# Leading steps, weight setup and who makes the low parts, in an attention and feed-forward kernel on one core

**Profile.** The page is one execution under the profiler, slowest core; times in us unless marked ns, Lnnn a source line. Parts: engine busy times, 40 slices in busy tenths (PEclk is TensorE's granted clock), DMA queues, the critical chain, the costliest instruction groups (busy, mean ns, idle before and its releaser), DMA issues.

```text
span 1367.1 us, 26049 instructions
## 1 busy us (share of the span) xinstructions
PE 1228.1 (90%) x7302; PEld 603.8 (44%) x7302; DVE 1110.2 (81%) x2190; ACT 761.2 (56%) x1593; POOL 1037.7 (76%) x966
## 2 busy tenths in 40 slices
PE   0345558999999999999999999999999999999997
PEld 0123334444444444444444444444444444444442
DVE  7998775888888888888888888888888888876553
ACT  1458875556656555555565555665655556553221
POOL 3659995888888888888888888888788878765552
PEclk9995667999999999999999999999999999999999
DMA  9816753666566656565566665566665576663222
GB/s 315 303 56 143 175 116 76 122 130 133 124 133 133 129 127 135 129 134 129 127 127 128 132 128 128 129 136 136 129 134 127 125 123 136 128 123 82 62 55 54
DMA packets 467286, 177.40 MB, mean 130 GB/s; under 512 B 431904, under 2 KB 436384, under 8 KB 466208
## 3 DMA queue, kind: packets, MB, share of 16 engines
q1 hardware_dynamic: 467232, 176.77, 58.0%
HBM read 55.05 MB, written 16.78 MB: 53 GB/s over the span
## 4 chain that ended last, share of the span: by engine, by line
PE 68%; POOL 9%; DVE 7%; issue 6%; ACT 4%; DMA 2%; SPq 2%; POOLq 0%; DVEq 0%; ACTq 0%
PE bk_gate L626 7%; PE bk_gate L627 7%; PE bk_gate L628 7%; PE bk_acc L626 7%; PE bk_up L628 7%; PE bk_up L627 7%; PE bk_up L626 7%; PE bk_acc L627 7%; PE bk_acc L628 7%; PE bk_row L626 2%; PE bk_row L627 2%; PE bk_row L628 2%; PE bk_s L600 2%; POOL area L821 2%; DVE area L1116 1%
## 5 line engine op out<-in xcount | busy, mean ns | idle before, releaser
L686 ACT ACTIVATE bk_ht<-area 128x512 f32<-128x512 f32 x128 | 77.0, 602 | 290.2 <-POOL area L836 290.2
L826 POOL TENSOR_TENSOR area<-area 128x512 f16<-128x512 f32 x128 | 148.2, 1158 | 102.1 <-ACT area L715 102.1
L821 POOL TENSOR_TENSOR area<-area 128x512 f32<-128x512 f32 x128 | 135.5, 1059 | 109.2 <-DVE area L977 109.1
L626 PE MATMUL bk_acc<-down_t,area 128*128 128x512 f16 x512 | 195.1, 381 | 6.3 <-DMA area<-area 6.2
L626 PE MATMUL bk_gate<-gate_t,area 128*128 128x512 f16 x512 | 194.8, 380 | 1.8 <-DVE area L995 0.7
L628 PE MATMUL bk_acc<-down_t,area 128*128 128x512 f16 x512 | 195.1, 381 | 0.0
L627 PE MATMUL bk_acc<-down_t,area 128*128 128x512 f16 x512 | 195.1, 381 | 0.0
L627 PE MATMUL bk_gate<-gate_t,area 128*128 128x512 f16 x512 | 194.6, 380 | 0.0
L628 PE MATMUL bk_gate<-gate_t,area 128*128 128x512 f16 x512 | 194.6, 380 | 0.0
L627 PE MATMUL bk_up<-up_t,area 128*128 128x512 f16 x512 | 194.0, 379 | 0.0
L626 PE MATMUL bk_up<-up_t,area 128*128 128x512 f16 x512 | 194.0, 379 | 0.0
(11 more groups left out here) (180 smaller groups left out, 2765.9 us busy)
## 6 DMA issues: line engine op xcount, KB each, us to landing
area<-in_x_dram SPq DMA_DIRECT2D x64, 256.0 KB, 2.8
area<-area SPq DMA_TRANSPOSE x576, 3.1
x_scratch<-area SPq DMA_DIRECT2D x32, 256.0 KB, 2.2
area<-x_scratch SPq DMA_DIRECT2D x32, 256.0 KB, 3.0
out_dram<-area SPq DMA_DIRECT2D x32, 256.0 KB, 2.2
gate_t<-in_L_ffn_gate_w_dram SPq DMA_DIRECT2D x4, 1024.0 KB, 10.3
up_t<-in_L_ffn_up_w_dram SPq DMA_DIRECT2D x1, 4096.0 KB, 17.4
down_t<-in_L_ffn_down_w_dram SPq DMA_DIRECT2D x1, 4096.0 KB, 18.9
```

Of the source, the lines that this page charges most:

```text
L626: pe.matmul(dst, lhs_hi, rhs_hi, start=start, stop=False)
L821: nc.gpsimd.tensor_tensor(blocks(hd), blocks(yq[(c - 1) % 2]), spread(hm[(c - 1) % 2], NB), ALU.mult).then_inc(hd_ready, 1)
L826: nc.gpsimd.tensor_tensor(hdp[:, 1, :], hd, hdp[:, 0, :], ALU.subtract).then_inc(hlo_ready, 1)
```

**Starting point.**

- time, median of 3: 1369.55 us (1368.49 to 1370.4)
- the profiled execution's own time: 1368.93 us
- its span in the trace: 1367.1 us
- TensorE busy: 1228.1 us (90%)
- VectorE busy: 1110.2 us (81%)
- GpSimd busy: 1037.7 us (76%)
- ScalarE busy: 761.2 us (56%)

**Task.**

```python
x = x + xattn(_layernorm(x), ctx, ctx, q_norm_w, k_norm_w, w_out)   # 16 heads of 32, 4 KV heads, RoPE, causal
x = x + ffn(_layernorm(x), gate_w, up_w, down_w)
# xattn: rms_norm of q and k, rope, then for each head
#   attn = softmax(where(causal, q @ k.T / sqrt(32), -1e30)); out = attn @ v; all heads @ w_out.T
# ffn, with mx_dequant = a float8 e4m3 round trip of blocks of 32 with scale max|block| / 448
#   h = silu(mx(x) @ mx(gate_w).T) * (mx(x) @ mx(up_w).T);  out = mx(h) @ mx(down_w).T
```

**Modification.** The scans of the up and down matrices are spread: one reduction in every second slot from slot 8 and slot 21, where they stood one to a slot from slots 5 and 10, and the exchanges of maxima between partitions move accordingly, from two to three after the gate's. The first gate load is issued ahead of the others, and VectorE handles the norm weights after its first gate scan. For the last 8 slots VectorE writes the low part in place of a TensorE matmul with a ScalarE copy. The last slot is turned in `bk_acc`, and TensorE waits for its low part only in step 2. In the last nine leading steps VectorE makes the low part of P in place of GpSimd.

```diff
@@ -42,7 +42,9 @@
 LEAD = 16
+TURN = -9
 EARLY = 23
+LAST = 8
 GROUP = 8
@@ -344,6 +346,10 @@
+        def low_by_vector(b, c):
+            return isinstance(b, int) and TURN <= b + c < 0
         def turned(b, n):
@@ -355,10 +361,11 @@
-        SEEN_AT = (0, 9, 14)
-        TOP_AT = (0, 11, 16)
-        SCALE_AT = (0, 13, 18)
-        EXCHANGE = ((PG, PG + 1), (PC, PU + 1), (PD, PD + 1))
+        SEEN_AT = (0, 4, 16, 29)
+        TOP_AT = (0, 6, 18, 31)
+        SCALE_AT = (0, 8, 20, 33)
+        SCAN_AT = (0, 8, 21)
+        EXCHANGE = ((PG, PG + 1), (PC, PO + 1), (PU, PU + 1), (PD, PD + 1))
@@ -368,12 +375,23 @@
+        def by_vector(t):
+            return is_wo(t) or t >= SLOTS - LAST
+        def lo_count(t):
+            if by_vector(t):
+                return t - WO_AT + 1 if is_wo(t) else t - (SLOTS - LAST) + KT + 1
+            return rounded(t) + 1
         def wait_lo(eng, t):
-            if is_wo(t):
-                eng.wait_ge(w_lo_wo, t - WO_AT + 1)
-            else:
-                eng.wait_ge(w_lo, rounded(t) + 1)
+            eng.wait_ge(w_lo_v if by_vector(t) else w_lo, lo_count(t))
+        def t_bank(t):
+            return bk_acc if t == SLOTS - 1 else t_banks[t % 3]
@@ -514,22 +532,27 @@
+            def load_gate(q):
+                sp.dma_start(scan[0][:, 2048 * q:2048 * q + 2048].rearrange(rows_of, k=512),
+                             gate_w.rearrange(row_major, p=P)[:, 4 * q:4 * q + 4, :]).then_inc(gate_in[q], 16)
+            load_gate(0)
             sp.dma_start(norm_b[:, 0:NH, :].rearrange("p h d -> p (h d)"),
...
                 sp.dma_start(dst[:], src).then_inc(angles_in, 16)
-            for q in range(4):
-                sp.dma_start(scan[0][:, 2048 * q:2048 * q + 2048].rearrange(rows_of, k=512),
-                             gate_w.rearrange(row_major, p=P)[:, 4 * q:4 * q + 4, :]).then_inc(gate_in[q], 16)
+            for q in range(1, 4):
+                load_gate(q)
             for dst, src in ((mask, causal), (ident, eye32), (ident16, eye16)):
...
             early_steps(0, step)
-            load_ring(2)
             sp.dma_start(ctx_all.rearrange("p (b c) -> p b c", c=CK),
                          ctx_in.rearrange("b t c -> t b c")).then_inc(ctx_all_in, 16)
+            load_ring(2)
             sp.dma_start(wo_raw.rearrange(rows_of, k=512), w_out.rearrange(row_major, p=P)).then_inc(wo_in, 16)
@@ -610,6 +633,8 @@
+                if not live and b + c == 2:
+                    wait_lo(pe, SLOTS - 1)
                 if ffn_live(b, c - 2):
@@ -628,13 +653,13 @@
             pe.wait_ge(consts_in, 48)
-            for i in range(SLOTS + 4):
+            for i in range(SLOTS + 2):
                 t = i - 4
-                if t >= 0 and not is_wo(t):
+                if t >= 0 and not by_vector(t):
                     if t == 0:
                     pe.wait_ge(w_hi, t + 1)
-                    pe.matmul(t_banks[t % 3][:].rearrange("p (k r) -> p k r", k=4), minus16[:], weight_slot(t)[0](0),
+                    pe.matmul(t_bank(t)[:].rearrange("p (k r) -> p k r", k=4), minus16[:], weight_slot(t)[0](0),
                               start=False, stop=True, skip_group_check=True).then_inc(w_rest, 1)
@@ -653,16 +678,18 @@
                         src = wd[rounded(t) % 2]
-                    if t >= 3:
+                    if 3 <= t < SLOTS - 1:
                         wait_lo(pe, t - 3)
                     for n in range(4):
-                        last = pe.matmul(t_banks[t % 3][:, n * P:(n + 1) * P], src[:, n * P:(n + 1) * P], ident[:],
+                        last = pe.matmul(t_bank(t)[:, n * P:(n + 1) * P], src[:, n * P:(n + 1) * P], ident[:],
                                          start=n == 0, stop=n == 3, is_transpose=True)
                     last.then_inc(w_t, 1)
+                if i == SCALE_AT[3] + 1:
+                    pe.wait_ge(w_scale, 3)
                 early_steps(i, step)
-            pe.wait_ge(w_lo, 3 * TILES)
-            pe.wait_ge(w_lo_wo, KT)
+            for t in range(SLOTS - 4, SLOTS - 2):
+                wait_lo(pe, t)
@@ -776,13 +803,13 @@
-            for i in range(-1, SLOTS + 4):
+            for i in range(-1, SLOTS + 3):
                 if i == SCALE_AT[1] + 1:
                 t = i - 4
-                if t >= 0 and not is_wo(t):
+                if t >= 0 and not by_vector(t):
                     act.wait_ge(w_rest, rounded(t) + 1)
-                    nc.scalar.activation(weight_slot(t)[0](1), t_banks[t % 3][:].rearrange("p (k r) -> p k r", k=4),
+                    nc.scalar.activation(weight_slot(t)[0](1), t_bank(t)[:].rearrange("p (k r) -> p k r", k=4),
                                          ACT.Copy).then_inc(w_lo, 1)
@@ -794,7 +821,7 @@
                     act.wait_ge(w_t, t + 1)
-                    src = t_banks[t % 3][:].rearrange("p (k r) -> p k r", k=4)
+                    src = t_bank(t)[:].rearrange("p (k r) -> p k r", k=4)
                     dst, scale = weight_slot(t)
@@ -825,8 +852,10 @@
-                if unit(2):
+                if unit(2) and not low_by_vector(b, c):
                     ge(pool, ph_ready, b + kc - 1)
+                    if not live and b + c == 0:
+                        ge(pool, pl_ready, b + kc - 2)
                     nc.gpsimd.tensor_tensor(pp[:, 1, :], sm[kc % 2].rearrange("p h t -> p (h t)"), pp[:, 0, :],
@@ -956,6 +985,12 @@
+                if unit(2) and low_by_vector(b, c):
+                    ge(v, pl_ready, b + kc - 2)
+                    ge(v, ph_ready, b + kc - 1)
+                    v.tensor_tensor(pp[:, 1, :], sm[kc % 2].rearrange("p h t -> p (h t)"), pp[:, 0, :],
+                                    ALU.subtract).then_inc(pl_ready, 1)
                 if tile_live(8):
@@ -1146,15 +1181,17 @@
                 link(v.reciprocal(inv2[:, c0:c1], pow2[:, c0:c1]))
-                link(v.tensor_scalar(wblk[n][:, 0, :], wblk[n][:, 0, :], col(inv2, (PG, PU, PD)[n]), -2.0 ** 14,
-                                     ALU.mult, ALU.mult))
-                v.sem_inc(w_scale, 1)
+                if n != 1:
+                    w = (0, 0, 1, 2)[n]
+                    link(v.tensor_scalar(wblk[w][:, 0, :], wblk[w][:, 0, :], col(inv2, c0), -2.0 ** 14,
+                                         ALU.mult, ALU.mult))
+                    v.sem_inc(w_scale, 1)
                 if n == 1:
...
                     v.sem_inc(fac_ready, 1)
-                if n == 2:
+                if n == 3:
                     link(v.tensor_scalar(FTH, col(pow2, PG), 2.0 ** -26, None, ALU.mult))
@@ -1171,33 +1208,40 @@
                     link(v.tensor_reduce(col(peak, PO), wo_raw, AX, ALU.max, apply_absolute_value=True))
-                for w, first in ((1, SEEN_AT[1] - 4), (2, SEEN_AT[2] - 4)):
-                    if first <= i < first + 4:
-                        if i == first:
+                    v.sem_inc(su_peak, 1)
+                for w in (1, 2):
+                    q, odd = divmod(i - SCAN_AT[w], 2)
+                    if odd == 0 and 0 <= q < 4:
+                        if q == 0:
                             v.wait_ge((up_in, down_in)[w - 1], 16)
-                        look_at(w, i - first)
-                    if i == first + 4:
+                        look_at(w, q)
+                    if i == SCAN_AT[w] + 7:
                         matrix_peak(w)
                         inverses(w, slice(0, TILES * NB))
-                for n in (1, 2):
+                for n in (1, 2, 3):
                     if i == TOP_AT[n]:
...
-            v.wait_ge(norm_in, 32)
...
-            v.sem_inc(tab_fac, 1)
+            def norm_scales():
+                v.wait_ge(norm_in, 32)
...
+                v.sem_inc(tab_fac, 1)
             for q in range(4):
+                if q == 1:
+                    norm_scales()
                 v.wait_ge(gate_in[q], 16)
@@ -1219,18 +1263,18 @@
                 t = i - 4
-                if t >= 0 and is_wo(t):
+                if t >= 0 and by_vector(t):
                     v.wait_ge(w_hi, t + 1)
-                    src = t_banks[t % 3][:].rearrange("p (k r) -> p k r", k=4)
+                    src = t_bank(t)[:].rearrange("p (k r) -> p k r", k=4)
                     dst, scale = weight_slot(t)
                     v.scalar_tensor_tensor(dst(1), src, scale, dst(0), ALU.mult, ALU.subtract
-                                           ).then_inc(w_lo_wo, 1)
+                                           ).then_inc(w_lo_v, 1)
                 if quantized:
...
                 early_steps(i, rest)
-            v.wait_ge(w_lo, 3 * TILES)
-            v.wait_ge(w_lo_wo, KT)
+            v.wait_ge(w_lo, 3 * TILES - LAST)
+            v.wait_ge(w_lo_v, KT + LAST)
             v.sem_inc(setup_done, 1)
```

More of the change, by code:

```diff
@@ L234, in bass_xattn_ffn @@
         w_lo = sem("w_lo")
-        w_lo_wo = sem("w_lo_wo")
+        w_lo_v = sem("w_lo_v")
         minus_ready = sem("minus_ready")
@@ L1186, in setup_item @@
                         make_scalings(n)
```

(16 more changed lines are left out.)

**Forecast.** With TensorE full in the untouched main part, only the setup's end counted, bounded by VectorE in both stages after the change. Terms -12 + 7 - 2.5 - 3 = -10.5 us gave 1359 us, range 1350 to 1370 us.

**Outcome.** Run time stayed within half a per cent, down by 0.4%.

| | before | after |
|---|---|---|
| time, median | 1369.55 us (7 runs, 1368.49 to 1370.65) | 1364.13 us (7 runs, 1363.06 to 1364.86) |
| ratio after / before | | 0.996, 95% interval 0.9949 to 0.9972 |
| the profiled execution's own time | 1368.93 us | 1364.13 us |
| its span | 1367.1 us | 1362.3 us |

The account below looks back on a forecast made before the run.

Parts of the forecast that it names:

- The main part is untouched, so only the end of the setup counts: After 240 us TensorE is busy 1058.1 of 1060.0 us and unchanged, so the outcome is how much earlier the setup ends.
- Slots 0 to 15 get 12 us shorter: From 28.3 to 90.6 us VectorE bounds; the down scan's four reductions, what follows them and an exchange leave: some 12 us less.
- The start gains 2.5 us: At the kernel's start VectorE opens with the gate scan rather than idling for norm weights until 6.73 us: about 2.5 us gained.
- The stage from slot 16 on grows by 7 us to 127: From 90.6 to 210.7 us VectorE becomes the bound with 120 us of work; with 6% of gaps, 7 us longer.
- Moving the low parts of P: From 90.6 to 210.7 us, nine low parts leave GpSimd, 11 us, leaving 101; VectorE receives them at about 0.7 us each.
- The drain at the end gains 3 us: At the setup's end, about 3 of 6.7 us gained where TensorE and ScalarE alternate on last low parts while VectorE idles.
- The way to the other side: Second setup stage: VectorE, waiting in order, stays 79% busy; 152 us, 32 longer, kernel near 1384 us; slower given 0.10.

**Why the prediction came out as it did.**

The main cause of the measured outcome: the change gains 8 us by thinning VectorE's scans out, the second of them into slots in which GpSimd used to bound the setup (with the scans bunched again the kernel took 1372.07 us against 1364.13), and giving VectorE the low parts of P takes back more than half of what the change could have given (with them back on GpSimd it took 1355.28 us, 8.9 us less). Neither size holds by itself, as each was measured with the other edit in place. From the kernel before, moving the low parts alone cost 3.9 us; all of the change but the spreading took 1372.07 us, 1.6 us less than that, which is what the start, the drain and the rest of the change are worth together; the spreading then gave the 7.9 us. The three make the -5.4 us of the outcome, up to the 0.2 us between the runs of the kernel before. By the other way, the change without the low parts gives -14.3 us and the low parts take back 8.9. By the traces, at the first gate product, the low parts cost 5.9 us in the kernel before and 5.6 in the kernel after, so that their price depends on the scans is not shown.

- **The main part is untouched, so only the end of the setup counts** (forecast): right. The first gate product came 4.3 us earlier, at 213.06 in place of 217.37 us, and the span is 4.8 us shorter. It holds within a few us only: with the scans bunched again the product came 8.2 us later than in the kernel after and the span was 5.9 us longer, and why 2.3 us of that were made up in the main part was not traced.
- **Slots 0 to 15 get 12 us shorter, as VectorE bounds them and the down scan leaves**: right, 13.8 us (62.3 to 48.5). VectorE's work in them fell by 12.6 us, 58.3 to 45.7, while GpSimd's stayed at 34.
- **The start gains 2.5 us**: 1.6 us. VectorE began at 6.09 us, not earlier, because the first gate load lands only then; before, it began at 6.73, when the norm weights had come.
- **The stage from slot 16 on grows by 7 us to 127**: this is the mis-sized term. It grew by 16.5, to 136.6 us, or by 15.2 if both kernels are measured to the start of slot 51. VectorE's work came to 120.2 us against 120 forecast; the gaps were larger, 6% forecast and 16.4 of 136.6 us, 12%, measured. Of these, 9.2 us stand directly in front of the nine low parts, where VectorE waits in program order for ScalarE's high part while the rounding of the next weight tile, for which GpSimd waits, is queued behind. The wait put in alone, with the work left on GpSimd, costs 5.3 us. That the work came out right is in part luck: the nine operations took 9.9 us and not 6 (0.68 us when GpSimd pauses as they begin, up to 1.54 when it does not), while only six of the eight low weight parts, 4.2 of the 6 us set down for them, fell into the stage.
- **Moving the low parts of P takes 11 us from GpSimd, down to 101, and adds 6 to VectorE's 114**: the 11 us gained nothing. By the forecast's own terms the stage without this move would have stood at 114 us for VectorE and 112 for GpSimd, so its sum gave no reason for the move; I had both numbers and did not ask for this variant. But such a sum does not give the price either. Moved alone in the kernel before, where GpSimd was busy 112.0 and VectorE 94.5 of 120.1 us, the low parts still cost 3.9 us, with VectorE's program standing still for 15.9 us before them. And in the slots in question GpSimd was the fuller engine without the move (64.0 us of 70, VectorE 53.4), and with it neither was full (54.9 and 58.1). What the sum did not price is the wait in order, and what queues behind it.
- **The drain at the end gains 3 us**: 4.1 us, from 0.2 us ahead of the kernel before at slot 51 to 4.3 us ahead at the first gate product. With the start of slot 51 as the mark the measured terms add up: -1.6 - 13.8 + 15.2 - 4.1 = -4.3 us. With the low parts of the last eight weight tiles made by TensorE and ScalarE again, the drain is 3.2 us longer but slot 51 starts 1.4 us earlier; the first gate product comes 1.8 us later, and the time, 1364.54 us, cannot be told from 1364.13. In the time, VectorE's help in the drain is close to neutral.
- **The way to the other side, VectorE is busy for only 79% of the stage from slot 16 on, as before, and the kernel ends at 1384 us**: its mechanism, waiting in order behind ScalarE, is what happened, in part. The share was 88%.

A long one of the nine operations seen beside GpSimd, in the kernel after, VectorE's timeline:

```profile
184.32 1.53 DVE L991 TENSOR_TENSOR area<-area 128x512 f16<-128x512 f32 x1 [2.89 <-ACT area L736]
```

and GpSimd's at the same time:

```profile
184.26 1.05 POOL L950 TENSOR_TENSOR area<-area 128x512 f32<-128x512 f32 x1
```

GpSimd began 0.06 us earlier, and VectorE ends 0.54 us after it. So it is with all six of the nine that took over 0.69 us: a GpSimd operation was under way when they began, and they end 0.54 or 0.55 us after it. The other three, 0.68 and 0.69 us long, began while GpSimd was idle. At 137.46 us it is the other way round:

```profile
137.46 0.68 DVE L991 TENSOR_TENSOR area<-area 128x512 f16<-128x512 f32 x1
```

```profile
137.62 1.42 POOL L950 TENSOR_TENSOR area<-area 128x512 f32<-128x512 f32 x1 [2.93 <-DVE area L1274]
```

VectorE's low part begins first and takes 0.68 us, and GpSimd's L950, begun 0.16 us later, takes 1.42 us instead of 1.05. The Trainium skill (SBUF — State Buffer, "SBUF: two separate sides") says that a VectorE operation with two SBUF inputs and a GpSimd operation that reads SBUF contend for one port pair, and that the one that starts first holds it for its whole instruction. The timelines agree with that to within 0.15 us: a full 0.68 or 1.05 us after the other's end would be 0.14 and 0.15 us later than what is seen.

What stays open: the time without the low parts on VectorE is 8.9 us below that of the kernel after, while the traces of the two show 5.6 us at the first gate product (207.50 and 213.06). The profiled execution of that kernel was its slowest, 1359.27 us against 1354.25 to 1356.18, and where the other three gained the rest was not traced. The mean granted clock of TensorE was 0.958 in the profiled one and 0.960 to 0.963 in the three; which is cause and which is effect is not shown. The wait and the work share the cost; 5.3 us (VectorE waits at the same nine places and does nothing) and 6.7 us (it does the nine operations one slot later, without a wait) add up to more than 8.9, so they overlap, and no run divides them further. No run has the scans bunched with the low parts of P on GpSimd, nor one scan spread without the other.

**What to carry to other kernels.**

When two engines bound a stage in turn, add up the work of both for the whole stage and move fixed work (here scans) into the stretch in which its engine has room: that was worth 8 us here without saving one operation. Before work is moved from one engine to the other, take the sums after the other moves: here, by the forecast's own sums, VectorE already stood at 114 us and GpSimd at 112. Nor is room by the sum enough: in the kernel before, VectorE had 25.6 us of it in the stage, and the move cost 3.9 us all the same. An operation moved to an in-order engine brings its wait along, and everything behind it stands still; look at what is next in that engine's program and who waits for it.

**What the runs showed of the hardware.**

A VectorE subtraction of two 128x512 operands in SBUF, one float32 and one float16, took 0.68 to 1.54 us in one and the same stage (nine of them, mean 1104 ns): 0.68 or 0.69 us where GpSimd was idle at its start, and otherwise until 0.54 or 0.55 us after the end of the GpSimd operation under way. Its two rounding operations, each with one operand in PSUM, took 0.63 to 0.69 us throughout. The price of such a subtraction read where GpSimd is idle is too low where GpSimd is busy 77% of the stage, as here. I had priced it by an operation that reads PSUM, 0.75 us.
